# Recurrence: state plus tanh of one three-tile group summed by TensorE in its PSUM bank

**Trace summary.** How to read it: one execution, slowest core, us unless ns; L and a number is a source line. 1 busy time by engine, 2 the same in 40 slices (tenths; PEclk the granted TensorE clock), 3 DMA queues, 4 the chain that set the end, 5 groups by cost and what they waited for, 6 DMA issues and landing times.

```text
span 915.0 us, 12891 instructions
## 1 busy us (share of the span) xinstructions
PE 743.2 (81%) x3855; PEld 560.8 (61%) x3855; DVE 524.8 (57%) x1962; ACT 402.1 (44%) x846; POOL 261.9 (29%) x312
## 2 busy tenths in 40 slices
PE   3794777777777666899999789999996979886997
PEld 2673655555555555553434368888885857675775
DVE  5426899999999547574431155555455064534454
ACT  4304677777776123535355442322322035501464
POOL 1025999999999117000000000000001010011000
PEclk9687999999999787799999969999999979987999
DMA  8505400000000000100000001121140000000011
GB/s 280 162 1 222 193 0 0 0 0 0 0 0 1 1 0 1 35 0 1 0 1 18 0 18 41 59 72 61 57 198 15 1 4 21 28 2 4 13 31 40
DMA packets 17106, 36.13 MB, mean 39 GB/s; under 512 B 3547, under 2 KB 14253, under 8 KB 16813
## 3 DMA queue, kind: packets, MB, share of 16 engines
q1 hardware_dynamic: 17068, 35.66, 11.2%
HBM read 27.03 MB, written 8.62 MB: 39 GB/s over the span
## 4 chain that ended last, share of the span: by engine, by line
PE 59%; POOL 14%; DVE 10%; issue 9%; ACT 4%; DMA 2%; SPq 0%; POOLq 0%; DVEq 0%; ACTq 0%
POOL rss L1112 10%; PE bank L625 8%; PE bank L721 6%; PE bank L570 6%; PE bank L571 5%; PE bank L572 5%; PE bank L776 4%; PE bank L518 4%; PE bank L782 4%; PE bank L519 3%; POOL work L1107 3%; PE bank L522 3%; PE bank L642 3%; PE bank L672 3%; DMA work<-in_adj_t 2%
## 5 line engine op out<-in xcount | busy, mean ns | idle before, releaser
L553 PE MATMUL bank<-ident,work 128*128 128x128 f32 x330 | 63.6, 298 | 67.4 <-ACT work L863 64.9
L1107 POOL TENSOR_TENSOR work<-work 128x384 f32<-128x384 f32 x120 | 112.1, 935 | 6.6 <-ACT work L859 5.5
L1256 DVE SCALAR_TENSOR_TENSOR x<-bank,wcol,x 128x128 f32<-128x128 f32 x242 | 68.4, 344 | 63.4 <-PE bank L782 34.0
L547 PE MATMUL bank<-f_m,work 128*128 128x128 f32 x660 | 103.7, 292 | 0.0
L1112 POOL TENSOR_TENSOR rss<-mv,power 128x3 f32<-128x3 f32 x120 | 99.2, 827 | 1.5 <-DVE mv L1547 1.5
L1535 DVE SCALAR_TENSOR_TENSOR work<-bank,rss,f_b 128x128 f32<-128x128 f32 x330 | 94.5, 339 | 6.4 <-POOL rss L1112 4.8
L1073 POOL TENSOR_TENSOR rss<-mv,power 128x4 f32<-128x4 f32 (+1 forms) x15 | 15.4, 1038 | 269.9 <-DVE mv L1170 269.9
L547 PEld LDWEIGHTS bank<-f_m,work 128*128 128x128 f32 x660 | 84.6, 195 | 11.8 <-ACT work L867 9.6
L989 ACT ACTIVATE work<-bank 128x512 f32<-128x512 f32 (+1 forms) x72 | 40.5, 562 | 114.7 <-PE bank L572 114.7
L553 PEld LDWEIGHTS bank<-ident,work 128*128 128x128 f32 x330 | 34.7, 143 | 90.4 <-ACT work L863 78.0
L859 ACT ACTIVATE work<-work 128x384 f32<-128x384 f32 x120 | 59.5, 496 | 65.0 <-DVE work L1535 59.1
(11 more groups left out here) (243 smaller groups left out, 1382.0 us busy)
## 6 DMA issues: line engine op xcount, KB each, us to landing
work<-in_adj_t SPq DMA_DIRECT2D x11, 704.0 KB, 6.2
adj_lo_store<-adj_lo SPq DMA_DIRECT2D x1, 7744.0 KB, 21.5
adj_lo<-adj_lo_store SPq DMA_DIRECT2D x6, 704.0 KB, 4.5
adj_lo<-adj_lo_store SPq DMA_DIRECT2D x1, 3520.0 KB, 14.3
work<-in_moe_w SPq DMA_DIRECT2D x16, 192.0 KB, 2.4
w_both<-in_l_w SPq DMA_DIRECT2D x14, 128.0 KB, 2.1
w_both<-in_moe_w SPq DMA_DIRECT2D x8, 192.0 KB, 2.4
w_both<-in_l_w SPq DMA_DIRECT2D x14, 64.0 KB, 1.9
```

Of the source, the lines that this page charges most:

```text
L547: last = mm(tile(PS[NF + g], n), tile(R[2], t), f0_m[:], start=True, stop=True)
L553: last = nc.tensor.transpose(tile(PS[g], n), tile(R[0], t), ident[:])
L1107: nc.gpsimd.tensor_tensor(R[0][:, c], R[0][:, c], R[1][:, c], ALU.add).then_inc(s_h1, 1)
```

**Old kernel.**

| | before |
|---|---|
| median of 3 runs | 916.5 us (914.23 to 920.33) |
| profiled execution: its time, its span | 916.79 us, 915.0 us |
| TensorE busy | 743.2 us (81%) |
| VectorE busy | 524.8 us (57%) |
| ScalarE busy | 402.1 us (44%) |
| GpSimd busy | 261.9 us (29%) |

**Reference program.**

```python
x = x + _L0_gnn_ref(_layernorm(x), adj, L0_gnn_W)
x = x + _L0_ffn_ref(_layernorm(x)[None], ...)[0]      # the recurrence
x = x + _L1_gnn_ref(...)                              # five more layers behind it
...
def _L0_ffn_ref(x, ln_w, ln_b, W, b):
    def step(h, _):
        h = h + 0.01 * jnp.tanh(h)
        h = h * jax.nn.sigmoid(h)
        h = _layernorm(h, ln_w, ln_b)
        h = jnp.einsum('bsc,dc->bsd', h, W) + b
        return (h, None)
    x, _ = jax.lax.scan(step, x, None, length=30)
    return x
```

**Modification.** For group 0 alone, GpSimd no longer adds tanh to the state. TensorE multiplies the state, and then the tanh, by the identity matrix into bank 0, the second product adding to the first, and ScalarE's silu reads the bank in place of the state in SBUF. A new semaphore counts these sums; GpSimd's own count now runs over three groups a turn. TensorE does the two products (128 x 384 each, float32) at the end of the slot, behind the transposes of group 3. Groups 1 to 3 are as before.

```diff
+SUMMED = 0
+def pool_sums(g, turn):
+
+    return turn * (NF - 1) + len([b for b in range(g + 1) if b != SUMMED])
...
@@ TensorE, end of its slot @@
                         last = nc.tensor.transpose(tile(PS[g], n), tile(R[0], t), ident[:])
                     last.then_inc(s_tr, 1)
+                if valid(4) and place(4) == SUMMED:
+                    g = place(4)
+                    out = PS[g][:, 0:P * len(FG[g])]
+                    pe.wait_ge(s_t, count(4))
+                    mm(out, ident[:], R[0][:, FCOLS[g]], start=True, stop=False)
+                    mm(out, ident[:], R[1][:, FCOLS[g]], start=False, stop=True).then_inc(s_sum, 1)
@@ ScalarE @@
                 if valid(3):
-                    c = FCOLS[place(3)]
-                    act.wait_ge(s_h1, count(3))
-                    nc.scalar.activation(R[0][:, c], R[0][:, c], ACT.Silu, scale=1 / GAIN).then_inc(s_h2, 1)
+                    g = place(3)
+                    c = FCOLS[g]
+                    if g == SUMMED:
+                        act.wait_ge(s_sum, turn(3) + 1)
+                        nc.scalar.activation(R[0][:, c], PS[g][:, 0:P * len(FG[g])], ACT.Silu, scale=1 / GAIN).then_inc(s_h2, 1)
+                    else:
+                        act.wait_ge(s_h1, pool_sums(g, turn(3)))
+                        nc.scalar.activation(R[0][:, c], R[0][:, c], ACT.Silu, scale=1 / GAIN).then_inc(s_h2, 1)
@@ GpSimd @@
-                if valid(4):
+                if valid(4) and place(4) != SUMMED:
                     c = FCOLS[place(4)]
                     pool.wait_ge(s_t, count(4))
                     nc.gpsimd.tensor_tensor(R[0][:, c], R[0][:, c], R[1][:, c], ALU.add).then_inc(s_h1, 1)
```

More of the change, by code:

```diff
@@ L50, in fixed @@
     def fixed(n):
-        slot(lambda c: (n + c) % NF, lambda c: n + c + 1, lambda c: 0 <= n + c < end)
+        slot(lambda c: (n + c) % NF, lambda c: n + c + 1, lambda c: 0 <= n + c < end, lambda c: (n + c) // NF)
     for n in range(-NF, 0):
@@ L56, in recurrent_slots @@
         for k in range(NF):
-            slot(lambda c: (k + c) % NF, lambda c: i * NF + (k + c + 1), lambda c: True)
+            slot(lambda c: (k + c) % NF, lambda c: i * NF + (k + c + 1), lambda c: True, lambda c: i + (k + c) // NF)
     for n in range(end - NF, end):
@@ L234, in build @@
         s_h1 = sem("h_plus_tanh")
+        s_sum = sem("h_plus_tanh_in_psum")
         s_h2 = sem("h_gated")
@@ L540, in _, with slot @@
             pe.wait_ge(s_f0_w, 1)
-            def slot(place, count, valid):
+            def slot(place, count, valid, turn):
                 if valid(1):
```

**Estimate beforehand.** TensorE's in-order chain to group 2's projection was to bind: a slip of 1.2 to 1.5 us, 0.1 to 0.3 us back, net 1.1 us over 30 turns, 949 us, taken as 947 us, range 932 to 959 us.

**Effect.** The edit cost 2.7% of the run time.

The kernel takes 939.6 us, median of 4 runs (938.24 to 942.29), against 915.4 us before, measured again beside it. The ratio is 1.0273 with a 95% interval of 1.0226 to 1.0321: slower, by 24 us. The forecast was 947 us in a range of 932 to 959 us.

What follows compares the result with a forecast made beforehand.

Steps and rivals of the forecast that it cites:

- Taking the add from GpSimd is worth little: Each recurrence turn: removing GpSimd's 1.00 us add saves only VectorE's 0.18 us wait, 5 us over 30 turns.
- The products stand in line ahead of group 2's, and the projection waits.: TensorE's queue: the sums precede group 2's products, so group 2's projection slips by 1.2 to 1.5 us a turn.
- Their size, 1.4 to 1.7 us a turn.: Identity products on TensorE: four records at 0.43 us, 1.7 us, or about 1.4 us if they follow more tightly.
- 0.1 to 0.3 us of it come back between group 2's projection and group 0's.: From group 2's projection to group 0's next: the 3.57 us shrink hardly, perhaps 0.1 to 0.3 us come back.
- Net 1.1 us a turn, 30 times, 947 us.: Whole recurrence: some 1.1 us a turn times 30, plus 33 us, 949 us; 947 us taken, between two rates.
- The way to the other side, the products hiding in idle TensorE time.: Products hide on TensorE, group 2's projection doesn't wait: 5 us less, 911 us; 5% chance of over 1% faster.

**Why the prediction was right, and which of its terms were off.**

The main cause of the 24 us: the two identity products take 1.29 us of TensorE's queue in every turn, ahead of work that ended only 0.25 us before VectorE took it. TensorE goes in order, so group 2's products by the weight start 1.19 us later, VectorE waits 0.88 us for them, and the turn grows from 6.92 to 7.86 us. Over the 29 turns from the first to the last tanh that is 27 us; the recurrence measured 26.8 us longer.

The 0.94 us a turn come out of four measured terms. The products take 1.29 us. Of these 0.10 us cost nothing, since TensorE stood waiting there before the change for ScalarE's copy of group 2's transposed tiles. The products by the weight came closer together by 0.11 us (0.83 in place of 0.94 us), their first weight load now starting 0.32 us ahead of them where it started with them. And where VectorE waits for them it starts 0.11 us after their end, so of the 0.25 us only 0.14 us were slack: 1.29 - 0.10 - 0.11 - 0.14 = 0.94. Before the change these products stood at 212.44 for 0.94 us. The other rows for these terms are their weight load (PEld) before the change, and the weight load and the products after it:

```profile
212.44 0.74 PEld L547 LDWEIGHTS bank<-f_m,work 128*128 128x128 f32 x6 [0.18 <-ACT work L867]
...
209.99 0.96 PEld L554 LDWEIGHTS bank<-f_m,work 128*128 128x128 f32 x6
210.31 0.83 PE L554 MATMUL bank<-f_m,work 128*128 128x128 f32 x6
```

The runs bear this out. With both products done but their result unused, and the add left where it was, the recurrence took the same 233.4 us and the wait was the same 0.88 us. With one product in place of two the wait fell by 0.65 us and the turn by 0.65 us (920.0 us), and the same four terms give 0.65 - 0.10 - 0.11 - 0.14 = 0.30 us for a turn that was 0.29 us longer than before the change. With the sum done for group 3 in place of group 0, two tiles wide in place of three, it stands ahead of group 1's products, which ended 0.69 us before VectorE took them: 0.87 us of TensorE then cost 0.10 us at that place, and the kernel took 914.5 us, ratio 0.9984 (0.9952 to 1.0016), no change that the runs can tell.

Point by point:

- **Taking the add from GpSimd is worth little, some 5 us.** Right in size: with the add left out and nothing in its place the kernel gained 5.7 us (0.24% to 1.11%), 3.2 us of it within the recurrence. That VectorE follows at once was right, but the size was read from the wrong gap. The 0.18 us that VectorE stood idle once a turn ahead of group 0's projection were read as a wait for GpSimd's root (the reciprocal root of the variance, which VectorE's projection needs). They stayed at 0.17 us whether GpSimd's root had ended 0.12 us or 0.26 us before, and the one projection of group 0 behind the loop had no such gap, so they are taken for the end of VectorE's loop. What GpSimd did hold back was group 2's projection, which began 0.03 us after the root that it needs, and a turn shortened by 0.06 us with the add left out (6.92 to 6.86 us). That 5 us were forecast from that gap and 5.7 us came out is luck.
- **The products stand in line ahead of group 2's, and the projection waits.** Right: group 3's transposes, the two identity products 0.28 us after their start, group 2's products by the weight at once behind, and VectorE's projection 0.11 us after their end, having waited 0.88 us.
- **Their size, 1.4 to 1.7 us a turn.** Too high: 1.29 us. The 0.43 us for a record of 384 columns are busy time by count of records, from another stage of the kernel. That quotient includes the end of each pair, during which the next instruction already runs. For the identity products themselves it is 10.5 / 26 = 0.40 us (`L566 PE MATMUL bank<-work,ident 128*128 128x384 f32 x26 | 10.5, 487 | 0.0`), though the next instruction starts after 0.32 us a record. In that other stage such a pair held the queue for 0.79 us, so its records are slower as well; why stays open. By the Trainium skill, a true float32 product makes four passes through the array (FP8 and Floating Point Precision, TensorE Precision Notes), and the Trainium skill has N/2.4 + 2.5 ns as the isolated gap of a single matmul at the high clock (TensorE: Matmul & The Clock Gate, Back-to-back issue gap). An estimate from these is 4 x 162.5 = 650 ns for 384 columns; the trace agrees with 0.64 us from the start of one product to that of the next, at a granted clock of 1.00, the 2.4 GHz level, and with 0.44 us for 256 columns where the same sum gives 437 ns.
- **0.1 to 0.3 us of it come back between group 2's projection and group 0's.** Missed: the stretch was 3.57 us before and 3.57 us after. VectorE's own instructions fill 3.40 us of it, where the prediction had about 3.3 us, and the gap ahead of group 0's projection the other 0.17 us. Nothing of the wait was earned back.
- **Net 1.1 us a turn, 30 times, 947 us.** It was 0.94 us a turn, so part of the nearness of 947 to 939.6 us is errors that cancel. At the middle of its ranges the prediction had about 0.25 us too much for the products; it took off 0.15 us too little for slack, the wait for the copy and the closer products; and it gave back 0.2 us too much. Thirty turns of 1.1 us on the 916.5 us measured first are 949 us; the last step to 947 us was a choice. The profiled span grew by 21.4 us, not 26.8, since this execution was 3.2 us shorter ahead of the first tanh and 2.2 us shorter behind the last. Such stretches differ between executions with the same program: behind the last tanh from 619.2 to 626.7 us among all these runs.
- **The way to the other side, the products hiding in idle TensorE time.** It didn't come for group 0, and moving the sum behind group 2's products (940.8 us) didn't help either: silu of group 0 came late there and VectorE's statistics waited 0.79 us for it. But such a place exists: for group 3 all but 0.10 us of the products hid. There was no gain even so: with group 0's add left out and no products at all the turn fell by only 0.06 us, less than the products of group 3 cost.

**What to carry to other kernels.**

In a software pipeline with in-order engines, the price of new work is its time on the engine less the slack between the work queued behind it and whoever takes that; read both from one turn of the timeline, at the exact place. Here the simple form gives 1.29 - 0.25 = 1.04 us for 0.94 us measured, and for group 3 it gives 0.87 - 0.69 = 0.18 us for 0.10 us measured. An engine that was 73% busy in the recurrence had 0.25 us at one place and 0.69 us at another. And before relieving the busiest engine (98% here), look which comes second: VectorE at 91%, with a gap of 0.17 us a turn that stayed, let the turn fall by only 0.06 us of 6.92 when 1.00 us was taken off the busiest.

**What the runs showed that was not expected.**

The profile's releaser can name the wrong cause for a short wait: the once-a-turn gap of VectorE was put down to GpSimd's root in the kernel before (0.18 us) and to "issue" after the change (0.17 us), though it is the same gap; and a true wait, 0.03 us for the root of group 2, was not listed at all. What tells them apart is the distance of the start from the end of the engine's own last instruction and from the end of the releaser. A float32 product with a moving operand (the one that streams through the array) of 384 columns shows as two records of 0.49 us mean, but the next begins after 0.64 us for the two: the length of a record isn't its price in the queue, the distance of the starts is. ScalarE's silu takes 0.49 us out of the bank and 0.51 us out of SBUF at 384 columns: where the operand lay made hardly a difference.
